# Expert parts placed at the end of the table, results laid out by copy and fetched copy by copy

### What is the reference?

```
x = x + attention(layernorm(x), ctx, ctx, mask)
xf = layernorm(x)                        # (896, 256)
scores = softmax(xf @ gw + gb)           # (896, 32)
indices, weights = 4 best of scores within the 4 best groups
for each expert e:                       # 32
    h = silu(xf @ w1[e] + b1[e]) * (xf @ w3[e] + b3[e])
    y += weight of e for the token * (h @ w2[e] + b2[e])
z = silu(xf @ sw1 + sb1) * (xf @ sw3 + sb3) @ sw2 + sb2
out = x + y + z
```

### What was edited?

Three things change.

1. **The table is filled from its end.** `free` = 59 minus the parts used is added to `ends`, so that unused parts come first. Two more instructions stand in the chain that leads to the slots.
2. **Results are laid out by copy.** The row of copy r of token t in `expert_out` is r x 896 + t in place of 4 x t + r. For this the marks and the constants `tag_i` and `copies` are other numbers.
3. **Results are fetched copy by copy.** For r = 3, 2, 1, 0 SP waits for all parts but the last r, and then loads copy r in SHARES[r] copies: two of four sequences each (448 KB) for r = 3, 2, 1, four of two sequences each (224 KB) for r = 0. DVE adds copy 3 of all sequences, then copy 2, 1 and 0. An addition waits for its rows, and for the addition to the same sequence one round earlier, eight instructions back.

```diff
-                pool.iota(tag_i[:], [[TOPK * S, B]], base=0, channel_multiplier=TOPK).then_inc(places, 1)
+                pool.iota(tag_i[:], [[S, B]], base=0, channel_multiplier=1).then_inc(places, 1)
...
-                for q in range(4):
-                    sp.wait_ge(y_sent[q], 16 * len(range(q, NBLK, 4)))
+                for r in reversed(range(TOPK)):
+                    for q in range(4):
+                        sp.wait_ge(y_sent[q], 16 * len(range(q, NBLK - r, 4)))
+                    wide = B // SHARES[r]
+                    for c in range(SHARES[r]):
+                        sp.dma_start(rows[:, r * B + c * wide:r * B + (c + 1) * wide, :],
+                                     ys[r * T + c * wide * S:r * T + (c + 1) * wide * S, :].rearrange("(b s) d -> s b d", s=S)
+                                     ).then_inc(rows_in[r][c], 16)
                 for b in range(B):
-                    sp.dma_start(rows[:, TOPK * b:TOPK * (b + 1), :].rearrange("s r d -> s (r d)"),
-                                 ys[TOPK * S * b:TOPK * S * (b + 1), :].rearrange("(s r) d -> s (r d)", r=TOPK)
-                                 ).then_inc(rows_in[b], 16)
-                for b in range(B):
-                    sp.wait_ge(summed, b + 1)
+                    sp.wait_ge(summed, (TOPK - 1) * B + b + 1)
                     sp.dma_start(out[b], x2[:, b, :]).then_inc(out_sent, 16)
...
-                chained(nc.vector.tensor_scalar(copies[:], count1[:, 0:TOPK], -1.0, None, ALU.add))
+                chained(nc.vector.tensor_scalar(copies[:], count1[:, 0:TOPK], -1.0, float(T), ALU.add, ALU.mult))
...
+                chained(nc.vector.tensor_scalar(free[:], ends[:, E - 1:E], -1.0, float(NBLK), ALU.mult, ALU.add))
+                chained(nc.vector.tensor_scalar(ends[:], ends[:], free[:], None, ALU.add))
...
-                for b in range(B):
-                    dve.wait_ge(rows_in[b], 16)
-                    if b == 0:
-                        dve.wait_ge(acc_ok, B)
-                    for r in range(TOPK):
-                        ins = nc.vector.scalar_tensor_tensor(x2[:, b, :], rows[:, TOPK * b + r, :], gate[:, b, r:r + 1],
-                                                             x2[:, b, :], ALU.mult, ALU.add)
-                        if r < TOPK - 1:
-                            chained(ins)
-                    ins.then_inc(summed, 1)
+                dve.wait_ge(acc_ok, B)
+                for n, r in enumerate(reversed(range(TOPK))):
+                    for b in range(B):
+                        dve.wait_ge(rows_in[r][b * SHARES[r] // B], 16)
+                        if n:
+                            dve.wait_ge(summed, (n - 1) * B + b + 1)
+                        nc.vector.scalar_tensor_tensor(x2[:, b, :], rows[:, r * B + b, :], gate[:, b, r:r + 1],
+                                                       x2[:, b, :], ALU.mult, ALU.add).then_inc(summed, 1)
```

More of the change, by code:

```diff
@@ L75, in xattn_moe_kernel @@
     LIM = -(-T // PART)
+    SHARES = (4, 2, 2, 2)
     STEP = 32
@@ L672, in xattn_moe_kernel @@
         y_sent = [sem(f"y_sent{q}") for q in range(4)]
-        rows_in = [sem(f"rows_in{b}") for b in range(B)]
+        rows_in = [[sem(f"rows_in{r}_{c}") for c in range(SHARES[r])] for r in range(TOPK)]
         summed = sem("summed")
@@ L711, in experts @@
             ends = sbe("ends", [P, E])
+            free = sbe("free", [P, 1])
             base1 = sbe("base1", [P, E])
```

### What does the profiler show before the change?

The page is one execution under the profiler, slowest core; times in us unless marked ns, Lnnn a source line. Parts: engine busy times, 40 slices in busy tenths (PEclk is TensorE's granted clock), DMA queues, the critical chain, the costliest instruction groups (busy, mean ns, idle before and its releaser), DMA issues.

```text
span 359.2 us, 7134 instructions
## 1 busy us (share of the span) xinstructions
PE 290.2 (81%) x2301; PEld 202.9 (56%) x2301; DVE 222.8 (62%) x708; ACT 150.9 (42%) x403; POOL 181.7 (51%) x188
## 2 busy tenths in 40 slices
PE   8999999999999999899898022199999999999000
PEld 3466666666666667656474011077778777776000
DVE  1678877767777778276969200065666666656097
ACT  1267666666566666515110000044545545544000
POOL 7266757565657566110027777307556555556200
PEclk9999999999999999999999555589999999999655
DMA  6795888959794900009502333385555455542495
GB/s 150 206 78 149 261 240 244 265 172 292 218 326 138 308 5 2 2 13 295 162 0 79 109 110 114 116 101 161 162 167 157 148 167 158 155 154 76 159 242 168
DMA packets 54013, 55.92 MB, mean 156 GB/s; under 512 B 18925, under 2 KB 45562, under 8 KB 53466
## 3 DMA queue, kind: packets, MB, share of 16 engines
q1 hardware_dynamic: 49610, 43.94, 45.6%
q0 software_dynamic: 4368, 11.52, 9.8%
HBM read 35.03 MB, written 20.41 MB: 154 GB/s over the span
## 4 chain that ended last, share of the span: by engine, by line
PE 29%; DVE 9%; POOL 9%; issue 4%; DMA 3%; ACT 0%; POOLq 0%; DVEq 0%; SPq 0%
PE ps L878 14%; POOL expert_rows L794 9%; PE ps L893 7%; DVE x L1119 4%; PE ps L870 3%; PE ps L887 2%; DMA b<-expert_out 1%; PE ps L816 1%; DMA expert_rows<-normed,slots 1%; DMA expert_out<-hs,to 1%; DMA xg<-expert_rows 1%; POOL expert_out L799 1%; PE ps L846 1%; PE ps L808 0%; PE ps L841 0%
## 5 line engine op out<-in xcount | busy, mean ns | idle before, releaser
L289 POOL TENSOR_SCALAR z<-z,zmax 112x375 f32<-112x375 f32 x64 | 78.7, 1241 | 52.7 <-DVE zmax L555 52.7
L799 POOL DMA_INDIRECT expert_out<-hs,to x59 | 56.6, 959 | 50.3 <-DVE hs L1088 35.2
L555 DVE CUSTOM_DVE_ANT_0 z<-ps,mask_sb 112x375 f32<-112x375 f32 x128 | 62.5, 546 | 28.8 <-PE ps L368 28.8
L483 ACT ACTIVATE pT<-ps 125x336 f32<-125x336 f32 x128 | 50.7, 448 | 38.1 <-PE ps L345 37.7
L878 PE MATMUL ps<-w,xgT 128*128 x236 | 64.1, 396 | 0.0
L345 PE MATMUL ps<-ident,z 112*125 112x112 f32 x384 | 56.6, 283 | 0.2 <-ACT pT L483 0.2
L345 PEld LDWEIGHTS ps<-ident,z 112*125 112x125 f32 x384 | 47.3, 188 | 15.4 <-ACT pT L483 7.3
L1106 DVE TENSOR_TENSOR hb<-ps,b 128x256 f32<-128x256 f32 x59 | 25.1, 425 | 49.1 <-PE ps L878 49.1
L794 POOL DMA_INDIRECT expert_rows<-normed,slots x32 | 32.4, 1014 | 35.1 <-DVE normed L1059 25.7
L878 PEld LDWEIGHTS ps<-w,xgT 128*128 128x128 f32 x236 | 43.5, 196 | 10.0 <-issue 1.8
L870 PE MATMUL ps<-ident,xg 128*128 128x128 f32 x118 | 24.0, 287 | 30.2 <-DMA xg<-expert_rows 30.2
(11 more groups left out here) (159 smaller groups left out, 348.8 us busy)
## 6 DMA issues: line engine op xcount, KB each, us to landing
xg<-expert_rows SPq DMA_DIRECT2D x59, 128.0 KB, 2.3
expert_rows<-zero SPq DMA_DIRECT2D x14, 512.0 KB, 10.0
w2s<-in_L_ffn_w SPq DMA_DIRECT2D x2, 2048.0 KB, 9.6
b<-in_L_ffn_b SPq DMA_DIRECT2D x2, 2048.0 KB, 14.1
b<-expert_out SPq DMA_DIRECT2D x8, 448.0 KB, 9.3
ctx_sb<-in_ctx SPq DMA_DIRECT2D x8, 375.0 KB
mask_sb<-in_mask_Bx1xSxS_ff SPq DMA_DIRECT2D x8, 164.1 KB, 2.4
expert_out<-hs,to POOLq DMA_INDIRECT x59, 2.8
```

The lines of the kernel that those rows point to most:

```text
L289: pool.tensor_scalar(z[:, n % RING, :], z[:, n % RING, :], zmax[:, n % RING:n % RING + 1], None, ALU.subtract).then_inc(by_pool, 1)
L483: nc.scalar.activation(pT[:, n % RING, :], ps[0:KP, T_BANK + at % 2, 0:KT * S], ACT.Exp).then_inc(ring_read, 1)
L555: nc.vector.tensor_tensor_reduce(out=z[:, n % RING, :], in0=ps[0:S, S_BANK + j, 0:SK], in1=mask_sb[:, b % 2, :], scale=-1.0 if j in ACT_HE ...
L799: pool.indirect_dma_start(ys, bass.IndirectOffsetOnAxis(ap=to[:, j:j + 1], axis=0), y_sb[:, j % 4, :], None).then_inc(y_sent[j % 4], 16)
```

### How long did it take before?

| | us |
|---|---|
| median of 3 runs (lowest, highest) | 362.15 (361.63, 363.35) |
| the profiled execution, whole time | 361.01 |
| its span, first to last instruction | 359.2 |
| PE busy | 290.2 |
| DVE busy | 222.8 |
| POOL busy | 181.7 |
| ACT busy | 150.9 |

### What was expected?

The prediction took DMA and DVE, both nearly full after 335.5, as the bound. Its terms, -4.2 at the last store and +0.44 for anchoring, gave -3.8 us: 358.3 from a median of 362.15, range 356.4 to 361.0.

### What happened to the run time?

Faster: a run takes 1.0% less time than it did.

| | before | changed |
|---|---|---|
| median of 20 runs each (lowest, highest) | 361.72 us (360.42, 364.29) | 358.37 us (356.12, 362.05) |
| the profiled execution, whole time | 361.01 | 357.5 |
| its span | 359.2 | 355.7 |

The ratio is 0.9897, 95% interval 0.9876 to 0.9919: 3.7 us less, between 2.9 and 4.5. It leaves out one execution of the changed kernel (362.05) that took over 1.5% longer than the fastest. The forecast was 3.8 less.

What follows compares the result with a forecast made beforehand.

Steps and rivals of the forecast that it cites:

- Start of the loads: First load of `rows` waits only for parts 0 to 55, so it is issued at 333.35, 3.76 us earlier.
- 333.8 forecast: Expected issue of the first load of `rows` in the new profile, with the two added table instructions counted.
- The stream doesn't run dry: Waits for parts 56 to 58 end at 334.4, 335.7, 337.0, while loads of 1.83 us each are still queued.
- fourth rival: Loads and last scatters hinder each other, first loads held until the end; only -1.1 us, 361.0; chance 0.05.
- Length of the stream: Loads of `rows`, first issue to last landing: 16.8 us plus 1.05 and 0.5, last rows landing at 351.7.
- 1.05 for scattered rows: Scattered rows of parts 57 and 58 share the DMA engines with the loads: 1.05 us, bounds 0 and 1.6.
- 0.5 for pieces: Reading `expert_out` in pieces of 1 KB lengthens the loads by 0.5 us, bounds -3.4 and +3.7.
- DVE: 32 additions 0.41 apart, 13.2 us for 15.8; waits for DMA throughout, ends 0.9 to 0.95 after the last rows.
- Stores: All eight released in the last 4 us or so; the last lands 2.8 us after the last load, at 354.5.
- 326 that the prediction named as a sign of being wrong: Stores released at the end drain at 326 GB/s, 0.35 us each; a lower rate would make the prediction wrong.
- Anchoring: Two more small instructions in the chain from counts to slots: +0.44 us, bounds 0.3 and 0.6.
- third rival: Short pieces slow the loads to 180 GB/s or below: +5.6 us on the sum, 363.9; chance 0.06.

Runs made afterwards that it cites:

- experiment 4: Kernel before with only the layout by copy, each partition's 4 KB loaded as four pieces of 1 KB; 361.57 us, ratio 1.0010.
- experiment 2: Changed kernel, but all four rounds of loads wait for all 59 parts; 361.31 us, ratio 0.9982.
- experiment 9: Changed kernel with every second store to the output issued by ACT in its own queue; 358.68 us, ratio 0.9880.
- 11: Changed kernel, each addition waiting for the one directly ahead, without a second wait inside a load; 360.35 us, ratio 0.9978.
- 3: Changed kernel, each addition waiting for the one directly ahead through the semaphore `summed`; 362.23 us, ratio 1.0014.
- experiment 6: Kernel before with only the two instructions that place used parts at the table's end; 362.55 us, ratio 1.0032.

### Why was the prediction right?

The change gained 3.7 us where 3.8 was forecast, closer than the measurement's own interval of 0.8 either way. That close it is luck: three terms were off by 0.5 to 1.3, and made up for each other. The mechanism, loads that start before the last parts are written and additions that no longer wait for each other, is what the runs show.

- **Start of the loads.** From part 55's scatter to the first load it was 6.33 before and is 2.48 now (331.85 to 334.33): 3.85, where I had 3.76. The first load was still 0.5 us later than the 333.8 forecast, since the front of this execution was late.
- **The stream doesn't run dry.** True, with less to spare than I thought. I had the waits for parts 57 and 58 end at 335.7 and 337.0; they ended at 339.9 and 342.9, because both scatters now share the engines with the loads. At those times loads were queued until 344.2 and 347.8. So 4 to 5 us of slack were left, not 7 to 9. The hindrance of the fourth rival was real (5.55 and 7.2 for a landing in place of 2.4); the loads already queued covered it.
- **Length of the stream.** Forecast 18.35 (16.8, 1.05 for scattered rows and 0.5 for pieces), measured 17.0 in the first profile, and 16.7 to 18.3 in eight others with the same loads or finer ones. The 0.5 for pieces isn't seen in experiment 4. Nor is the 1.05 in experiment 2, which has the scatters out of the way and takes 17.0 as well. Fetching copy by copy may take a microsecond more than by sequence (15.4 to 16.8 in three profiles); that is not shown, and no run here says what would do it.
- **DVE.** I had it waiting throughout and ending 0.95 after the last rows. It did wait at each load up to 347.88 (1.3 us in all), but not after, and ended 1.4 after the last rows. The 0.95 left out what had piled up: when the second load of copy 1 lands, twelve additions are open, 4.9 at my 0.41, and the four loads left take 3.66 at my 1.83, so my own numbers give 1.26. Over all it is a tie: DVE needs 12.8 without a wait, and from the first landing to the last the loads take 17.0 less 4.2, which is 12.8 too.
- **Stores.** I had the last one issued at DVE's end and landing 2.8 after the last rows. In fact the first left at 350.0 and none stood in a queue (2.0 each), but SP issued one every 0.46, while the additions that release them end 0.40 apart. That cost I had put at nothing. So the last left 0.5 after DVE's end and landed 3.9 after the last rows, 1.1 more: 0.4 of it by DVE, 0.5 by SP, 0.2 by the landing. At one store of 112 KB each 0.46 they drain at 250 GB/s, below the 326 that the prediction named as a sign of being wrong, and SP is the reason, not the DMA engines: with two queues (experiment 9) the last one left at DVE's end.
- **Anchoring.** 0.47 for 0.44.
- **Together:** first load +0.5, stream -1.3, end +1.1, so 355.2 against 354.9 for the last landing.

The gain has two halves that need each other. Without the early start 0.7 of 3.7 us are left (experiment 2), with the early start but chained additions 0.8 or nothing (11, 3). The third rival of the prediction, slow short pieces, found nothing to stand on. It says there that each engine gets seven times as many pieces; it is four times as many.

### What carries over to other kernels?

When two engines keep pace at the end of a kernel, as the additions (1.96 us for a sequence) and the loads did here, starting one earlier gains little until the other is shortened too; do both, and then look for the next limit at once. A chain of short vector instructions pays for waiting on the one directly ahead (0.52 or 0.59 from start to start, 0.40 without), and going round the data in another order removes it for nothing. Try rows laid out for 128 partitions where bulk loads set the time: here the same bytes came at 325 GB/s in place of 276 and were in 3 us earlier.

### What did the hardware show that I had not expected?

- Indirect scatters of 128 rows that land 2.4 us after their issue took 5.55 and 7.2 us beside the bulk loads, though they come from another queue; their landing, not their issue, is what a wait sees.
- Loads into 112 partitions ran at 250 GB/s and 280 (experiment 6) with pieces of 4 KB, and at 276 (the changed kernel) and 278 (experiment 4) with pieces of 1 KB, all at a DMA share of 0.99 to 1.09; 128 partitions gave 325 at 0.98.
- An addition that waits for the one directly ahead starts 0.52 or 0.59 after it, though the rows have long been there; which of the two went with the wait that stood as an instruction of its own, not with how many there were.
- A store of 112 KB kept SP from issuing the next for 0.46 us, more than the 0.40 of the addition that releases it.
